# Written-out expert loop on TensorE, with the addresses of weight blocks worked out one tile ahead

## The edit

The hardware loop is gone: all 47 tiles are written out in TensorE's program. A block's address is no longer formed where its matmul is issued. `at_expert` takes the block as a view on bytes and has its address put into a register (`lower_ap`), once for each of the 16 blocks of W1 and 8 blocks of W2; the 24 and 12 matmuls of the tile then use these registers. This register work for W1 of tile j+2 and W2 of tile j+1 stands between the W2 matmuls of tile j, four blocks after every second matmul. The experts' numbers are loaded twice, 24 ahead of the first tile and 23 between W1 of tile 23 and W2 of tile 22, instead of 3, three times 13, and 9. Matmuls, transposes, their data, their order and all other engines are as before.

```diff
--- before.py
+++ after.py
@@ -42,12 +42,13 @@
 BRING = 3
 XRING = 4
 BEHIND = 7
-STEPS = 12
+LOADS = (0, 24, 48)
 
 F32 = mybir.dt.float32
 BF16 = mybir.dt.bfloat16
 I32 = mybir.dt.int32
 U32 = mybir.dt.uint32
+U8 = mybir.dt.uint8
 ALU = mybir.AluOpType
 ACT = mybir.ActivationFunctionType
 X = mybir.AxisListType.X
@@ -1116,71 +1117,91 @@
             pe.wait_ge(late_lo, E // 4)
             pe.wait_ge(ei_rdy, 1)
 
-            def turn_tokens(j, k, slot, free):
-                pe.wait_ge(xg_in[slot], 4 * (j - slot) + 16)
-                if free:
+            w1_bytes, w2_bytes = w1[:, :, :].bitcast(U8), w2[:, :, :].bitcast(U8)
+
+            def at_expert(w, e, o, n, stationary):
+
+                ap = w[:, bass.ds(e, 1), 2 * o:2 * (o + n)].rearrange("p o n -> p (o n)").bitcast(BF16)
+                pe.lower_ap(ap, for_matmul_weights=stationary)
+                return ap
+
+            def w1_block(e, f, c, a):
+                return at_expert(w1_bytes, e, (2 * c + a) * F + f * P, P, True)
+
+            def w2_block(e, c, r):
+                return at_expert(w2_bytes, e, (2 * c + r) * H, H, False)
+
+            W1_BLOCKS = [(f, c, a) for f in range(FC) for c in range(KC) for a in range(2)]
+            W2_BLOCKS = [(c, r) for c in range(FC) for r in range(2)]
+
+            def turn_tokens(j):
+                pe.wait_ge(xg_in[j % XRING], 16 * (j // XRING + 1))
+                if j >= 2:
                     pe.wait_ge(xgT_cp, j - 1)
                 for c in range(4):
-                    ins = pe.transpose(ps[:, k, c * P // 2:(c + 1) * P // 2].bitcast(BF16),
-                                       xg[:, slot, c * P:(c + 1) * P], identb[:, :])
+                    ins = pe.transpose(ps[:, j % 2, c * P // 2:(c + 1) * P // 2].bitcast(BF16),
+                                       xg[:, j % XRING, c * P:(c + 1) * P], identb[:, :])
                 ins.then_inc(xgT_rdy, 1)
 
-            def through_w1(j, k, e, free):
+            def through_w1(j, blocks):
+                k = j % 2
                 pe.wait_ge(xgT_cp, j + 1)
-                if free:
+                if j >= 2:
                     pe.wait_ge(h_act, j - 1)
                 terms = [(a, r, c) for c in range(KC) for a, r in ((0, 0), (0, 1), (1, 0))]
                 for f in range(FC):
                     for n, (a, r, c) in enumerate(terms):
-                        o = (2 * c + a) * F + f * P
-                        ins = pe.matmul(ps[:, 2 + k, f * P:(f + 1) * P],
-                                        w1[:, bass.ds(e, 1), o:o + P].rearrange("p o n -> p (o n)"),
+                        ins = pe.matmul(ps[:, 2 + k, f * P:(f + 1) * P], blocks[f, c, a],
                                         xgT[:, k, (r * KC + c) * P:(r * KC + c + 1) * P],
                                         start=(n == 0), stop=(n == len(terms) - 1))
                 ins.then_inc(h_rdy, 1)
 
-            def through_w2(j, k, e, free):
+            def through_w2(j, blocks, ahead):
+
+                k = j % 2
                 pe.wait_ge(h_lo, j + 1)
-                if free:
+                if j >= 2:
                     pe.wait_ge(y_cp, j - 1)
                 terms = [(c, h, r) for c in range(FC) for h, r in ((hhi, 0), (hhi, 1), (hlo, 0))]
                 for n, (c, h, r) in enumerate(terms):
-                    o = (2 * c + r) * H
-                    ins = pe.matmul(ps[:, 4 + k, 0:H], h[:, k, c * P:(c + 1) * P],
-                                    w2[:, bass.ds(e, 1), o:o + H].rearrange("p o n -> p (o n)"),
+                    ins = pe.matmul(ps[:, 4 + k, 0:H], h[:, k, c * P:(c + 1) * P], blocks[c, r],
                                     start=(n == 0), stop=(n == len(terms) - 1))
+                    if n % 2 == 1:
+                        ahead(n // 2)
                 ins.then_inc(y_rdy, 1)
 
-            def tile_step(j, k, slot, e0, e1):
-
-                known = isinstance(j, int)
-                if not (known and j + 2 >= MOE_TILES):
-                    turn_tokens(j + 2, k, (slot + 2) % XRING, True)
-                if not (known and j + 1 >= MOE_TILES):
-                    through_w1(j + 1, 1 - k, e1, not (known and j < 1))
-                through_w2(j, k, e0, not (known and j < 2))
-
-
-            number = [pe.alloc_register(f"expert{n}") for n in range(STEPS + 1)]
-
-            def experts(j, count):
-                pe.load(number[:count], ei[0:1, bass.ds(j + 2, count)])
-                return [pe.snap(reg, min_val=0, max_val=E - 1) for reg in number[:count]]
-
-            e = experts(0, 3)
-            turn_tokens(0, 0, 0, False)
-            turn_tokens(1, 1, 1, False)
-            through_w1(0, 0, e[0], False)
-            tile_step(0, 0, 0, e[0], e[1])
-            tile_step(1, 1, 1, e[1], e[2])
-            with pe.Fori(0, (MOE_TILES - 4) // STEPS) as jj:
-                e = experts(STEPS * jj + 2, STEPS + 1)
-                for n in range(STEPS):
-                    tile_step(STEPS * jj + 2 + n, n % 2, (2 + n) % XRING, e[n], e[n + 1])
-            done = 2 + (MOE_TILES - 4) // STEPS * STEPS
-            e = experts(done, MOE_TILES - done)
-            for n in range(MOE_TILES - done):
-                tile_step(done + n, n % 2, (done + n) % XRING, e[n], e[min(n + 1, len(e) - 1)])
+            number = [pe.alloc_register(f"expert{n}") for n in range(MOE_TILES)]
+            e = []
+
+            def experts():
+                n, upto = len(e), min(LOADS[LOADS.index(len(e)) + 1], MOE_TILES)
+                pe.load(number[n:upto], ei[0:1, n + 2:upto + 2])
+                e.extend(pe.snap(reg, min_val=0, max_val=E - 1) for reg in number[n:upto])
+
+            experts()
+            in_w1 = {b: w1_block(e[0], *b) for b in W1_BLOCKS}
+            in_w2 = {b: w2_block(e[0], *b) for b in W2_BLOCKS}
+            turn_tokens(0)
+            turn_tokens(1)
+            through_w1(0, in_w1)
+            in_w1 = {b: w1_block(e[1], *b) for b in W1_BLOCKS}
+            for j in range(MOE_TILES):
+                if j + 2 < MOE_TILES:
+                    turn_tokens(j + 2)
+                if j + 1 < MOE_TILES:
+                    through_w1(j + 1, in_w1)
+                if j + 2 == len(e) < MOE_TILES:
+                    experts()
+                next_w1, next_w2 = {}, {}
+
+                def ahead(n):
+                    if n < 4 and j + 2 < MOE_TILES:
+                        next_w1.update({b: w1_block(e[j + 2], *b) for b in W1_BLOCKS[4 * n:4 * n + 4]})
+                    if n >= 4 and j + 1 < MOE_TILES:
+                        next_w2.update({b: w2_block(e[j + 1], *b) for b in W2_BLOCKS[4 * n - 16:4 * n - 12]})
+
+                through_w2(j, in_w2, ahead)
+                in_w1, in_w2 = next_w1, next_w2
 
 
 # ---- launch: one core; inputs as the kernel wants them laid out, output as the reference has it
```

## The computation

```python
logits = x @ router_w                        # x: 2048 x 256, router_w: 256 x 16
top_vals, top_ids = jax.lax.top_k(logits, 2)
probs = jax.nn.softmax(top_vals, axis=-1)
combine = zeros((T, 16)).at[arange(T)[:, None], top_ids].add(probs)
out = jnp.zeros_like(x)
for e in range(16):
    h = jax.nn.silu(x @ W1[e]) @ W2[e]       # W1[e]: 256 x 512, W2[e]: 512 x 256
    out = out + combine[:, e:e + 1] * h
x = _layernorm(x + out)
```

## Baseline

| | before |
|---|---|
| median of 3 executions | 519.47 us (519.3 to 519.97) |
| profiled execution, its own time | 521.63 us |
| its span in the profile | 519.2 us |
| mean granted TensorE clock | 0.857 |
| PE busy (TensorE matmul) | 394.2 us, 76% |
| PEld busy (TensorE weight load, overlaps PE) | 273.3 us, 53% |
| DVE busy (VectorE) | 271.3 us, 52% |
| ACT busy (ScalarE) | 219.0 us, 42% |
| POOL busy (GpSimd) | 252.1 us, 49% |
| instructions loaded (queues q8 and q14) | 0.44 MB |

### Its profile

The page is one execution under the profiler, slowest core; times in us unless marked ns, Lnnn a source line. Parts: engine busy times, 40 slices in busy tenths (PEclk is TensorE's granted clock), DMA queues, the critical chain, the costliest instruction groups (busy, mean ns, idle before and its releaser), DMA issues. The chain is left out here.

```text
span 519.2 us, 10808 instructions
## 1 busy us (share of the span) xinstructions
PE 394.2 (76%) x3583; PEld 273.3 (53%) x3587; DVE 271.3 (52%) x630; ACT 219.0 (42%) x368; POOL 252.1 (49%) x303
## 2 busy tenths in 40 slices
PE   2997799999999997765544019999899899999000
PEld 0563355445555444464433008888788788788000
DVE  2634567777787772289875612332233233232294
ACT  3542157777787779234224002222222222222245
POOL 3000046667666677226677645555455455552150
PEclk9997569999999999796655558999899999999655
DMA  8799434455646523524532012222122122221624
GB/s 288 253 325 243 84 83 125 122 164 137 160 115 168 159 54 113 162 77 127 84 82 80 0 28 74 76 79 75 56 80 79 62 79 81 61 73 42 239 105 162
DMA packets 47722, 60.39 MB, mean 116 GB/s; under 512 B 6138, under 2 KB 37258, under 8 KB 47690
## 3 DMA queue, kind: packets, MB, share of 16 engines
q1 hardware_dynamic: 42122, 47.58, 31.7%
q0 software_dynamic: 5568, 12.37, 8.1%
HBM read 40.80 MB, written 18.90 MB: 115 GB/s over the span
## 5 line engine op out<-in xcount | busy, mean ns | idle before, releaser
L707 DVE TENSOR_REDUCE m<-ps 128x1 f32<-128x512 f32 (+3 forms) x176 | 102.8, 634 | 43.0 <-PE ps L984 42.9
L1136 PE MATMUL ps<-hold_q,w 128*128 128x128 bf16 x1128 | 90.8, 227 | 0.0
L1136 PEld LDWEIGHTS ps<-hold_q,w 128*128 x1128 | 76.8, 99 | 9.7 <-issue 0.2
L882 DVE TENSOR_TENSOR wqkv<-wqkv 128x512 bf16<-128x512 f32 x47 | 32.6, 694 | 92.4 <-ACT wqkv L630 92.4
L510 POOL DMA_INDIRECT hold_v<-x_scr,gidx x47 | 45.1, 960 | 62.1 <-PE ps L1124 57.0
L460 POOL TENSOR_SCALAR_AFFINE_SELECT w<-w 128x256 f32<-128x256 f32 x64 | 26.0, 406 | 101.1 <-ACT w L580 101.1
L580 ACT ACTIVATE w<-ps 128x1024 f32<-128x1024 f32 (+1 forms) x64 | 58.5, 916 | 35.3 <-PE ps L1002 35.3
L630 ACT ACTIVATE wqkv<-ps 128x512 f32<-128x512 f32 x47 | 28.1, 597 | 105.9 <-PE ps L1136 105.9
L1149 PE MATMUL ps<-w,wqkv 128*128 x564 | 70.5, 275 | 0.5
L981 PE MATMUL ps<-w,hold_q 66*128 66x512 bf16 (+3 forms) x256 | 65.9, 328 | 6.2 <-DMA hold_q<-maskb 3.2
L516 POOL DMA_INDIRECT y_scr<-hold_q,yidx x47 | 46.2, 983 | 26.1 <-ACT hold_q L636 13.9
(11 more groups left out here) (144 smaller groups left out, 506.6 us busy)
## 6 DMA issues: line engine op xcount, KB each, us to landing
hold_w<-W_dram SPq DMA_DIRECT2D x32, 512.0 KB, 5.0
q_scr<-w SPq DMA_DIRECT2D x16, 256.0 KB, 3.1
k_scr<-w SPq DMA_DIRECT2D x16, 256.0 KB, 3.3
hold_q<-q_scr SPq DMA_DIRECT2D x16, 256.0 KB, 3.9
w<-k_scr SPq DMA_DIRECT2D x16, 256.0 KB, 4.7
w<-y_scr SPq DMA_DIRECT2D x4, 1024.0 KB, 9.2
ax<-xT_dram SPq DMA_DIRECT2D x4, 512.0 KB, 7.3
x_scr<-hold_q SPq DMA_DIRECT2D x4, 512.0 KB, 5.3
```

What stands on the lines that cost most here:

```text
L707: dve.tensor_reduce(m8[:, g % 2, heads[0]:heads[-1] + 1, i], bank, X, ALU.max).then_inc(bank_free, 1)
L882: dve.tensor_tensor(hlo[:, k, :], hf[:, k, :], hhi[:, k, :], ALU.subtract).then_inc(h_lo, 1)
L1136: ins = pe.matmul(ps[:, 2 + k, f * P:(f + 1) * P], w1[:, bass.ds(e, 1), o:o + P].rearrange("p o n -> p (o n)"), xgT[:, k, (r * KC + c) * P ...
```

## Forecast, written ahead of the run

The prediction took TensorE alone, slowed by its sequencer, to bound the experts. 16 to 23 us from the pace, 2 us from the stops and nothing for the first load summed to some 22 us: 497.5 us, range 490 to 510 us.

## On the chip

Run time went down by 4.4%.

The kernel takes 496.56 us (median of 4 executions, 496.28 to 497.53), against 519.38 us before: a ratio of 0.956, with a 95% interval of 0.955 to 0.958. That is 22.8 us less, inside the predicted range and 1 us from the predicted time. The profiled execution took 496.33 us and shows a span of 493.9 us.

A forecast was written before the change was run, and what follows sets the result against it.

The forecast's parts named there:

- TensorE alone sets the pace: Over the experts: the other engines are busy at most 1.95 us of a tile of 3.40 us.
- the step: In the expert tiles: blocks addressed per tile fall from up to 36 to 24, moved where the queue can cover them.
- the forecast 2.9 to 3.05 us a tile: Expert tiles: time needed if the sequencer's surplus shrinks by a third, close to the data path's 2.87 us.
- the sequencer's surplus: In an expert tile: sequencer time beyond issuing, estimated at perhaps 1.2 to 1.6 us of 3.44, to shrink by a third.
- The term: At the loop's rounds: three stops (4.3 us of waits) become one, loading 23 registers instead of 13; 2 us gained.
- costs nothing: Ahead of the first tile: the 24 numbers load while the first gather is under way, at no cost.
- 16 to 23 us from the pace: Over the experts: gain from about 42 slow tiles coming down to 2.9 to 3.05 us each.
- two terms of the wrong sign: Stops at the loop's rounds, forecast 2 us gained, and the load ahead of the first tile, forecast to cost nothing.
- a rival: Expert loop, from a follow-up's expectation: the hardware loop held TensorE back; written out, 2.87 us a tile, 497 us; no chance given.

The follow-up runs named there:

- the first experiment: Kernel after the change, still written out with two large loads, but each address formed at its first matmul on a bf16 view as before: 518.41 us, ratio 0.997.

## Review

### Why the prediction was right

**What bounds the experts.** The prediction said that TensorE alone sets the pace, and that its sequencer, not its array, makes a tile last 3.4 us instead of 2.87 us, because it forms a block's address ahead of nearly every matmul. (A tile is 4 transposes, 24 matmuls of W1 and 12 of W2.) That holds, and taking register instructions and operations out of that stream is the main cause of the gain. With the loop written out and the addresses formed as before, a tile took 3.40 us and the kernel 518.4 us; with the same 24 addresses in 5 packed register instructions instead of 24 separate ones it took 2.87 us and 495.4 us; with the hardware loop kept and only the addresses so packed it took 490.7 us, all of the gain and more. The trace of before shows it directly: in the slow tiles the weight loads with a new address start 95 ns after the register instruction that forms it, again and again, while in the quick tile behind a stop that instruction was 0.63 to 1.46 us ahead.

Over 46 tiles the quicker pace is worth about 25 us. W1 of tile 0 to W1 of tile 46 took 164.5 us, of which about 7 us went into four stops and the slow tiles behind them, and 46 times 2.875 is 132.2 us.

The 2.87 us is read as the array's own. The 24 matmuls of W1 in 1.34 us are 55.8 ns each, and in none of the eight traces do they take less. Nor does any distance of two tiles fall below 2.87 us, apart from the first and the last (which has no transposes), whether a tile holds 24 register instructions or 5. In the quick tile of before the register instructions are up to 1.46 us ahead of their weight loads, which is read as a queue of weight loads and matmuls between the sequencer and the array. The trace of the first experiment agrees: behind its stop, with W2 in 2.72 us at a granted clock of 0.50, two tiles of the slow form passed at 2.87 and 2.88 us before the pace fell back to 3.4 us.

**How the change removes the work.** Here the step failed, though the size came out. The prediction said that the blocks addressed per tile fall from 36 to 24, and that the gain comes from this and from moving the work to a place where the queue can cover it. The first is not so: a tile of before formed 24 addresses already, in 24 register instructions of the trace. The second happened, but gained nothing. The gain has two other parts. Counting in bytes makes an address one operation instead of three: alone it took the tile from 3.40 to 3.21 us and the kernel from 518.4 to 509.7 us. Standing in a row lets the build pack them: 5 instructions in place of 24, with the same 25 operations, took it from 3.21 to 2.87 us and from 509.7 to 495.4 us. Working a tile ahead added nothing: with the addresses formed right ahead of their use the kernel took 495.4 us, with the change 496.6 us, and W1 of tile 0 to W1 of tile 46 took 139.9 us in both. That the forecast 2.9 to 3.05 us a tile came near the 2.87 us is luck: it took a third off the sequencer's surplus for 12 addresses of a tile that were not formed before either.

**The stops.** The prediction counted 2 us gained where three stops become one. There were four, and they cost about 7 us before, with the slow tiles behind them. The one load of 23 registers costs 7.9 us: 5.4 us in which TensorE stands, and then W2 in 2.72 us at a granted clock of 0.50 and W1 in 2.14 us at 0.64. So about 1 us was lost, not gained. The term was sized as if a load cost hardly more for more registers, but this load lasts 5.75 us in the trace, where those of 13 registers before lasted 1.12 to 1.26 us. Their number alone does not account for that: the 23 took 0.25 us each, the 13 less than 0.1 us each. What goes with the difference in all traces is where in the array of the experts' numbers the load starts, at an element that four divides (the loads of 13) or not (this one); no run changed that alone.

**The start.** The prediction said that the load of 24 registers ahead of the first tile costs nothing, since the first gather is under way. It does not fit under it. The load lasts 5.86 us and the gather landed 2.56 us before TensorE came, so W1 of tile 0 began 8.4 us after the slots' transpose instead of 6.7 us, 1.7 us later. With 3 or 12 registers loaded there it took 6.5 to 6.6 us. Not all of it is the load: with the same 24 registers but the addresses not worked out ahead it took 7.8 us, so about 0.6 us goes to forming the first tile's addresses ahead of its transposes.

**The sum.** The prediction had 16 to 23 us from the pace, 2 from the stops and 0 from the start, 22 in all. Measured are about 25 us, less 1 and less 1.7, which meets the 22.8 us of the medians within 1 us. The total was right because the pace, undersized, paid for two terms of the wrong sign.

**The loop.** That writing out the loop would help was tested as a rival and fell: 0.3% alone (ratio 0.997, 0.995 to 0.999), with the two large loads in it. With packed addresses the kernel that keeps its loop is even the quicker one, 490.7 against 495.4 us with both measured on the same chip. Its start is 1.2 us shorter, and its stops are together about 4 us shorter, because its loads last 0.8 to 1.3 us and not 5.8 us. With the loop written out and mostly six registers loaded at a time the kernel took 491.5 us, a ratio of 0.943 (0.940 to 0.947) against 0.942 (0.937 to 0.946) with the loop, so with small loads the loop and the written-out program can't be told apart. In the kernel that keeps its loop, the first round's end, with its branch and a load of 13 registers, cost 1.0 us. The branch itself took 0.23 us, and it began at 353.18 us, 1.7 us before TensorE stood. So no run shows a branch that is worth unrolling away.

### What to carry to other kernels

When an engine's small instructions come farther apart than they do right after a stop at the same clock, look for register instructions between them: count them in the built program, count offsets in bytes so that an address is one addition, and let several addresses stand in a row so that they are packed. Here that took the tile from 3.40 to 2.87 us, and it needed neither unrolling (490.7 us with the loop) nor working ahead (495.4 us without it, 496.6 us with it). Look up how long each load of indices into registers lasts: here one of 24 registers lasted 5.86 us and delayed the start by 1.1 us with the addresses formed at their use, and one of 23 lasted 5.75 us, stopped the engine for 5.4 us and had W2 behind it at a granted clock of 0.50. Load a few at a time and, as far as these traces show, from an element that four divides.

### What the runs showed of the hardware

- A separate register instruction between matmuls held TensorE's stream by at least 18 ns (19 fewer per tile, with the same operations, brought 3.21 to 2.87 us, the least that any trace shows for such a tile), and an operation inside one by about 6 ns (31 fewer brought 3.40 to 3.21 us). Both are estimates from those paces. The instructions' own times in the trace fit the second: 46 ns with three operations and 32 ns with one.
- A load of 23 registers from SBUF stopped TensorE for 5.4 us where it began 1.2 us before TensorE stood (the kernel after), and for 6.4 us where it began 0.2 us before (written out, addresses formed as before).
- How long a load of registers from SBUF lasted depended on where it started as well as on its size. From an element (of 4 bytes) that four divides, 13 registers took 1.12 to 1.26 us, 9 took 0.85 and 1.06 us, and 6 took 0.96 to 0.97 us. From one that it does not divide, 24 and 23 took 5.66 to 5.87 us, 12 took 3.06 to 3.19 us, and 6 took 1.58 to 1.60 us, which is about 0.25 us for each register. Why is not shown.
- Loads of 12 between W1 and W2 lengthened the distance of two tiles by 2.6 to 3.8 us, loads of six by 0.3 us from an element that four divides and by 1.0 us from another, and one of 13 at the head of a loop's round, with the addresses packed, by 0.9 and 1.0 us.
- The length of a stop alone did not settle the clock behind it. The granted clock was 0.50 in W2 behind the stop of 5.4 us. Behind two stops of 1.65 us before the change it was 0.63 and 1.00. Behind the three stops of 2.5, 2.6 and 2.1 us with loads of twelve it was 1.00, 1.00 and 0.50.
